# Moving two of six gate products and the rounding of x to GpSimd, and turning x earlier

### What does this kernel compute?

```python
def _act_fake_quant(x, clip_factor):
    scale = jax.nn.sigmoid(clip_factor) * jnp.max(jnp.abs(x)) / QMAX
    return jnp.clip(_ste_round(x / scale), -QMAX - 1.0, QMAX) * scale
...
xq = _act_fake_quant(x, clip_x[0])
gate = jnp.einsum('bsh,ih->bsi', xq, _weight_fake_quant(w_gate))
up = jnp.einsum('bsh,ih->bsi', xq, _weight_fake_quant(w_up))
h = _act_fake_quant(jax.nn.silu(gate) * up, clip_down[0])
return jnp.einsum('bsi,hi->bsh', h, _weight_fake_quant(w_down))
```

### What does the change do?

GpSimd now also rounds x (from the loaded tile, ahead of its clip), two pairs ahead, after its product of the second tile. The products of the second and fifth tile of a pair (numbers 1 and 4) move to GpSimd: ScalarE writes Silu of the gate to one tile of SBUF, then copies the scaled up product out of PSUM to another, which frees the banks, and GpSimd multiplies the two into h. VectorE keeps the other four products and all peaks. TensorE turns the next pair's x after the second tile in place of the fourth, and ScalarE copies it out ahead of the fourth tile's Silu in place of the sixth's.

```diff
--- before.py
+++ after.py
@@ -1236,11 +1236,15 @@
         PIECE = 2
         PIECES = -(-NI // PIECE)
         PT = 2 * T
+        POOLED = (1, 4)
+        TURN_AFTER = 1
         OWN_PAIRS = OWN // 2
         x = ring(XR, "x", [P, 2 * NT, D])
         xq = ring(XR, "xq", [P, 2 * NT, D])
         xT = ring(2, "xT", [P, ND, PT], BF16)
         si = ring(BANKS, "si", [P, PT])
+        sip = ring(2, "sip", [P, PT])
+        upp = ring(2, "upp", [P, PT])
         h = ring(2, "h", [P, NI, PT])
         parts = sb("parts", [P, PAIRS * PIECES])
         sg = sb("sg", [P, NI])
@@ -1264,10 +1268,21 @@
         s_gp = sem("gate_product")
         s_up = sem("up_product")
         s_si = sem("silu")
+        s_sip = sem("silu_for_pool")
+        s_upp = sem("up_for_pool")
         s_h = sem("h")
+        s_hp = sem("h_by_pool")
         s_pk = sem("peak_parts")
         block = ctx.enter_context(nc.Block())
         tiles = [(j, min(P, I - j * P)) for j in range(NI)]
+
+        def pooled(n):
+
+            return n // NI * len(POOLED) + sum(j < n % NI for j in POOLED)
+
+        def held(n):
+
+            return n - pooled(n)
 
         @block.sync
         def _(sp):
@@ -1279,7 +1294,8 @@
                              ).then_inc(s_x[i % XR], 16)
                 if XR <= i < OWN_PAIRS + XR:
                     store = i - XR
-                    sp.wait_ge(s_h, NI * (store + 1))
+                    sp.wait_ge(s_h, held(NI * (store + 1)))
+                    sp.wait_ge(s_hp, pooled(NI * (store + 1)))
                     for b in range(2):
                         sp.dma_start(hs[2 * store + b, :, :].rearrange("p (j t) -> p j t", j=NI),
                                      h[store % 2][:, :, b * T:(b + 1) * T]).then_inc(s_out[store % 2], 16)
@@ -1291,11 +1307,33 @@
             pool.memset(rounder[:, :], MAGIC).then_inc(s_z, 1)
             for p in range(2):
                 pool.memset(h[p][:, NI - 1, :], 0.0).then_inc(s_z, 1)
-            for i in range(PAIRS):
-
+            pool.wait_ge(s_sc, 1)
+
+            def clipped(i):
+                pool.wait_ge(s_x[i % XR], 16 * (i // XR + 1))
+                if i >= XR:
+                    pool.wait_ge(s_tr, ND * (i - XR + 1))
+                pool.tensor_scalar(xq[i % XR][:, :, :], x[i % XR][:, :, :], g[:, 2:3], MAGIC,
+                                   ALU.mult, ALU.add).then_inc(s_rd, 1)
                 pool.wait_ge(s_rd, i + 1)
                 pool.tensor_scalar(xq[i % XR][:, :, :], xq[i % XR][:, :, :], MAGIC + QMAX, MAGIC - QMAX - 1.0,
                                    ALU.min, ALU.max).then_inc(s_cl, 1)
+
+            for i in range(AHEAD):
+                clipped(i)
+            for i in range(PAIRS):
+                if 2 <= i < OWN_PAIRS + 2:
+                    pool.wait_ge(s_out[i % 2], 32 * (i // 2))
+                for j in POOLED:
+                    k = pooled(NI * i + j)
+                    if i >= 2:
+                        pool.wait_ge(s_pk, PIECES * (i - 2) + j // PIECE + 1)
+                    pool.wait_ge(s_sip, k + 1)
+                    pool.wait_ge(s_upp, k + 1)
+                    pool.tensor_tensor(h[i % 2][:, j, :], upp[k % 2][:, :], sip[k % 2][:, :],
+                                       ALU.mult).then_inc(s_hp, 1)
+                    if j == POOLED[0] and i + AHEAD < PAIRS:
+                        clipped(i + AHEAD)
 
         @block.scalar
         def _(act):
@@ -1303,36 +1341,34 @@
             act.wait_ge(s_sc, 1)
             act.wait_ge(s_z, 3)
 
-            def rounded(i):
-                act.wait_ge(s_x[i % XR], 16 * (i // XR + 1))
-
-                if i >= XR:
-                    act.wait_ge(s_tr, ND * (i - XR + 1))
-                act.activation(xq[i % XR][:, :, :], x[i % XR][:, :, :], ACT.Identity, bias=rounder[:, :],
-                               scale=g[:, 2:3]).then_inc(s_rd, 1)
-
             def integers(i):
                 for k in range(ND):
                     act.wait_ge(s_tr, ND * i + k + 1)
                     act.activation(xT[i % 2][:, k, :], tr[k][:, :], ACT.Identity,
                                    bias=K.magic[:, :]).then_inc(s_xT, 1)
 
-            for i in range(AHEAD):
-                rounded(i)
             integers(0)
             for i in range(PAIRS):
                 more = i + 1 < PAIRS
                 for j, m in tiles:
-                    if i + AHEAD < PAIRS and j == 1:
-                        rounded(i + AHEAD)
-                    if more and j == NI - 1:
+                    if more and j == TURN_AFTER + 2:
                         integers(i + 1)
                     n = NI * i + j
                     act.wait_ge(s_gp, n + 1)
-
-                    if n >= BANKS:
-                        act.wait_ge(s_h, n - BANKS + 1)
-                    act.activation(si[n % BANKS][0:m, :], gate[n % BANKS][0:m, :], ACT.Silu,
+                    if j in POOLED:
+                        k = pooled(n)
+                        if k >= 2:
+                            act.wait_ge(s_hp, k - 1)
+                        act.activation(sip[k % 2][:, :], gate[n % BANKS][:, :], ACT.Silu,
+                                       scale=sg[:, j:j + 1]).then_inc(s_sip, 1)
+                        act.wait_ge(s_up, n + 1)
+                        act.activation(upp[k % 2][:, :], up[n % BANKS][:, :], ACT.Copy,
+                                       scale=su[:, j:j + 1]).then_inc(s_upp, 1)
+                        continue
+                    k = held(n)
+                    if k >= BANKS:
+                        act.wait_ge(s_h, k - BANKS + 1)
+                    act.activation(si[k % BANKS][0:m, :], gate[n % BANKS][0:m, :], ACT.Silu,
                                    scale=sg[0:m, j:j + 1]).then_inc(s_si, 1)
 
         @block.vector
@@ -1364,7 +1400,8 @@
             def peak(i, piece):
                 j0, j1 = piece * PIECE, min(NI, (piece + 1) * PIECE)
                 part = i * PIECES + piece
-                dve.wait_ge(s_h, NI * i + j1)
+                dve.wait_ge(s_h, held(NI * i + j1))
+                dve.wait_ge(s_hp, pooled(NI * i + j1))
                 dve.tensor_reduce(parts[:, part:part + 1], h[i % 2][:, j0:j1, :], axis=mybir.AxisListType.XY,
                                   op=ALU.max, apply_absolute_value=True).then_inc(s_pk, 1)
 
@@ -1374,10 +1411,12 @@
                     dve.wait_ge(s_out[i % 2], 32 * (i // 2))
                 for j, m in tiles:
                     t = NI * i + j
-                    dve.wait_ge(s_up, t + 1)
-                    dve.wait_ge(s_si, t + 1)
-                    dve.scalar_tensor_tensor(h[i % 2][0:m, j, :], up[t % BANKS][0:m, :], su[0:m, j:j + 1],
-                                             si[t % BANKS][0:m, :], ALU.mult, ALU.mult).then_inc(s_h, 1)
+                    k = held(t)
+                    if j not in POOLED:
+                        dve.wait_ge(s_up, t + 1)
+                        dve.wait_ge(s_si, k + 1)
+                        dve.scalar_tensor_tensor(h[i % 2][0:m, j, :], up[t % BANKS][0:m, :], su[0:m, j:j + 1],
+                                                 si[k % BANKS][0:m, :], ALU.mult, ALU.mult).then_inc(s_h, 1)
                     if i and j % PIECE == 0:
                         peak(i - 1, j // PIECE)
             for piece in range(PIECES):
@@ -1409,13 +1448,17 @@
                         pe.wait_ge(s_xT, ND * (i + 1))
 
                     if n >= BANKS:
-                        pe.wait_ge(s_h, n - BANKS + 1)
+                        before = n - BANKS
+                        if before % NI in POOLED:
+                            pe.wait_ge(s_upp, pooled(before) + 1)
+                        else:
+                            pe.wait_ge(s_h, held(before) + 1)
                     for w, out, done in ((K.wg, gate, s_gp), (K.wu, up, s_up)):
                         for k in range(ND):
                             last = pe.matmul(out[n % BANKS][0:m, :], w[:, k, j * P:j * P + m], xT[i % 2][:, k, :],
                                              start=k == 0, stop=k == ND - 1)
                         last.then_inc(done, 1)
-                    if i + 1 < PAIRS and j == BANKS:
+                    if i + 1 < PAIRS and j == TURN_AFTER:
                         turn(i + 1)
```

### What did one profiled run look like?

How to read it: one execution, slowest core, us unless ns; L and a number is a source line. 1 busy time by engine, 2 the same in 40 slices (tenths; PEclk the granted TensorE clock), 3 DMA queues, 4 the chain that set the end, 5 groups by cost and what they waited for, 6 DMA issues and landing times. The chain is left out here.

```text
span 1861.8 us, 31574 instructions; the slowest of 8 cores (1849.9 to 1861.8 us)
## 1 busy us (share of the span) xinstructions
PE 1561.3 (84%) x10074; PEld 1200.3 (64%) x10074; DVE 1281.3 (69%) x3595; ACT 960.4 (52%) x2447; POOL 681.8 (37%) x1574
## 2 busy tenths in 40 slices
PE   4799999999999999999999588885477777766546
PEld 4588888888888888888887234442355555534445
DVE  3367777777777676777754599998366666536795
ACT  2455565555555565555545578885134444434241
POOL 2656556565656556565642111110311121100101
PEclk9899999999999999999999799998598999976777
DMA  4344435333333323333311452221100110001000
GB/s 109 101 118 124 131 94 118 82 95 82 103 86 87 103 74 99 80 94 85 100 52 34 138 160 75 69 68 40 44 8 22 42 51 7 7 12 37 23 23 23
DMA packets 222100, 135.01 MB, mean 73 GB/s; under 512 B 76104, under 2 KB 220656, under 8 KB 221936
## 3 DMA queue, kind: packets, MB, share of 16 engines
q1 hardware_dynamic: 220272, 132.14, 25.3%
q10 hardware_dynamic: 1664, 0.86, 0.2%
HBM read 92.58 MB, written 40.37 MB: 71 GB/s over the span
## 5 line engine op out<-in xcount | busy, mean ns | idle before, releaser
L1016 PE MATMUL a_f<-a_xT,a_Wqgv 128*128 128x256 f32 x768 | 179.0, 383 | 0.1
L1016 PEld LDWEIGHTS a_f<-a_xT,a_Wqgv 128*128 128x128 f32 x768 | 141.1, 190 | 23.1 <-issue 6.3
L753 DVE BATCH_NORM_STATS2 a_stats<-a_x 128x6 f32<-128x256 f32 x384 | 134.0, 412 | 21.7 <-DMA a_Wo<-in_L_attn_Wo 21.7
L1335 ACT ACTIVATE b_si<-b_g,b_sg 128x512 f32<-128x512 f32 x192 | 127.5, 683 | 41.2 <-PE b_g L1415 35.3
L1379 DVE SCALAR_TENSOR_TENSOR b_h<-b_u,b_su,b_si 128x512 f32<-128x512 f32 x192 | 134.0, 733 | 20.3 <-ACT b_si L1335 19.7
L1415 PE MATMUL b_g<-b_xT,k_wg 128*128 128x512 bf16 (+1 forms) x384 | 117.9, 389 | 30.7 <-ACT b_xT L1317 16.5
L448 POOL TENSOR_TENSOR a_rstd<-a_mv,a_lneps 128x4 f32<-128x4 f32 x96 | 19.3, 201 | 326.0 <-DVE a_mv L761 325.3
L483 POOL TENSOR_TENSOR a_Xb<-a_Xb,a_outer 32x14 f32<-32x14 f32 (+6 forms) x448 | 114.1, 255 | 35.1
L479 POOL TENSOR_TENSOR a_outer<-a_Xb,a_Gb 32x14 f32<-32x14 f32 (+6 forms) x448 | 112.2, 251 | 35.3
L1415 PE MATMUL b_u<-b_xT,k_wu 128*128 128x512 bf16 (+1 forms) x384 | 116.2, 385 | 0.0
L1368 DVE TENSOR_REDUCE b_parts<-b_h 128x1 f32<-128x1024 f32 x96 | 115.0, 1199 | 0.0
(11 more groups left out here) (373 smaller groups left out, 4251.4 us busy)
## 6 DMA issues: line engine op xcount, KB each, us to landing
a_x<-in_x SPq DMA_DIRECT2D x64, 256.0 KB, 4.4
a_xT<-in_xT SPq DMA_DIRECT2D x64, 256.0 KB, 5.0
xn_scratch<-a_xno SPq DMA_DIRECT2D x64, 256.0 KB, 2.2
b_x<-xn_scratch SPq DMA_DIRECT2D x32, 512.0 KB, 3.7
a_U_rows<-a_U SPq DMA_DIRECT2D x64, 128.0 KB
a_N<-a_N_rows SPq DMA_DIRECT2D x32, 256.0 KB, 3.0
a_M<-a_M_rows SPq DMA_DIRECT2D x32, 256.0 KB, 3.4
h_scratch<-b_h SPq DMA_DIRECT2D x8, 768.0 KB, 6.0
```

The lines of the kernel that those rows point to most:

```text
L753: dve.bn_stats(stats[n][p][:, t, :], x[s][:, t, :]).then_inc(s_st[n], 1)
L1016: last = pe.matmul(bank[:, at:at + T], Wqgv[:, m, k, :], xT[s][:, k, :], start=k == 0, stop=k == ND - 1)
L1335: act.activation(si[n % BANKS][0:m, :], gate[n % BANKS][0:m, :], ACT.Silu, scale=sg[0:m, j:j + 1]).then_inc(s_si, 1)
```

### How fast was the old version?

| what | value |
|---|---|
| median time of the runs | 1865.63 us (lowest 1864.11) |
| the profiled execution: its own time, its span on the slowest core | 1863.63 us, 1861.8 us |
| busy over the span: TensorE, VectorE, ScalarE, GpSimd | 84%, 69%, 52%, 37% |
| first and last product of the gate-and-up stage on TensorE start at | 1045.7 us, 1287.2 us |
| busy in 1060 to 1275 us (215 us): TensorE, VectorE, ScalarE, GpSimd | 187.24, 208.59, 172.71, 29.11 us |
| granted TensorE clock in 1060 to 1275 us | 0.99 |
| ScalarE's rounding waited there for the load of x | 8.6 us, 4 times |
| GpSimd: the clip of x, 128x1024 | 1040 ns each |
| GpSimd: a product or sum of two 128x512 f32 tiles in SBUF (line 458, attention) | 1262 ns each |
| ScalarE: Silu 128x512 from PSUM; a Copy 128x512 from PSUM (line 701, attention) | 685 ns; 586 ns each |
| ScalarE: the one table load of the stage | 1.28 us |

### What was expected?

The prediction took VectorE to bound the kernel before at 7.33 us per pair, then a loop of 6.5 us: 25 us saved over 32 pairs, plus some 2 us from fewer late loads of x, giving 1839 us, 1826 to 1852.

### What happened to the run time?

New time over old: 0.9871, so faster.

The changed kernel takes 1842.9 us in the median (1836.11 to 1846.58, four runs) against 1868.48 us for the kernel before, run beside it: a ratio of 0.9871, 95% interval 0.9841 to 0.99. It is faster by 1.3%, within 2%. One of the four runs of the kernel before fell in a slower state of the chip (2000.72 us) and is left out of the ratio; the median of the other three is 1865.63 us, 22.7 us above the changed kernel.

The account below looks back on a forecast made before the run.

Parts of the forecast that it names:

- a shorter way round the gate-and-up stage: Gate-and-up stage: each pair of batches takes 6.5 us in place of 7.33, saving 25 us over 32 pairs.
- fewer waits for x: First pairs of the stage: ScalarE no longer stands still for late loads of x (8.6 us), some 2 us saved.
- VectorE set the pace: Stage before the change: six products and three peaks back to back on VectorE, 7.33 us per pair; TensorE and ScalarE wait.
- a loop through the bank of the fourth tile: Changed stage: the next pair's first tile needs the fourth tile's bank; the way round takes 6.5 us, no engine alone limits.
- hand-overs: In the changed stage's 6.5 us per pair: about 0.15 us for passing work on, counted with the fourth tile's product.
- TensorE's own sum: TensorE in the changed stage: twelve half tiles of 0.43 us and the turn of 0.88 us, 6.0 us per pair.
- a gain of over 2%: Whole kernel: needs a pace under 6.2 us per pair, at the engines' own busy times; chance 0.1.
- The way to a slower kernel: ScalarE: PSUM copies and Silu each load an activation table, four per pair, about 160 us, near 2,030 us; slower: 0.02.

### Why was the prediction right, and where its sum was short?

1,839 us was forecast, 1,826 to 1,852, and 1842.9 measured. The forecast took 27 us off the 1865.63 us of the kernel before, 25 by a shorter way round the gate-and-up stage for each pair of batches and 2 by fewer waits for x. The stage lost 23 us on the mean of the cores: 20 and 3.

**What bounded the kernel before.** The prediction held that VectorE set the pace, with six products and three peaks back to back for 7.33 us a pair, and that TensorE and ScalarE waited for it. That was right: it was busy for 208.59 of 215 us, and when x was turned earlier, with all products left on VectorE, the pace stayed at 7.33 us and the total at 0.999 (0.9947 to 1.0032) of the kernel before.

**Why it is faster.** The main cause is the pace of the stage. With two of six products gone from VectorE a pair takes 6.70 us in place of 7.33, which is 20 of the 23 us that the stage lost. The whole of it took all three parts of the change. With the turn of x put back behind the fourth tile the pace was 7.45 us, no better than before, since the first tile of the next pair then waits for xT, the turned x, and ScalarE's copies of it out of PSUM (the xT copies) wait behind the fifth tile's Silu and copy. With the rounding of x put back on ScalarE that engine was full (177.37 of 185 us) at 6.96 us, and the stage 12 us longer. The prediction took the three together and didn't price them apart.

**What bounds it now.** The prediction said that no engine alone would set the pace but a loop through the bank of the fourth tile, on which the next pair's first tile waits. That was right: the busiest engine, TensorE, is at 93% and stands idle for 0.37 us in front of that tile in every pair, and when the xT copies and the second of the three peaks were both moved out of this loop, the same instructions ran at 6.30 us.

**The terms that were too small.** The prediction put the loop at 6.5 us, and it is 6.70, or 6 us more over 32 pairs; against 7.33 its 6.5 would have saved some 26 us, which it rounded to 25. The largest piece, 0.09 us, are hand-overs: 0.24 us (0.10 from the end of ScalarE's Silu to VectorE's product, 0.14 from the product's end to TensorE) where the sum had 0.15. Another 0.07 us is a way that the sum left out. It followed ScalarE only (Silu of the third tile, two xT copies, Silu of the fourth); the way by VectorE (product of the third tile, second peak, product of the fourth) is longer. The product of the fourth tile starts 1.13 us after that peak, which is as long as a peak held VectorE before, and 0.17 us after its Silu's end, where the product of the third tile starts 0.10 us after its own. With the xT copies moved behind that Silu, the Silu was ready 1.03 us ahead of its product, and the pace was still 6.70 us. The last 0.04 us are spread over the instructions of the way.

**TensorE's own sum.** The prediction put it at 6.0 us a pair and gave a gain of over 2%, with a loop under 6.2 us, a chance of 0.1. With both instructions moved out of the loop TensorE was busy for 110.00 of 110 us at 6.30 us a pair. Its steps into and out of the tile of 64 rows took 0.52 to 0.53 us each there, where the sum had 0.43 for every half tile. So with these instructions a pace under 6.2 us was hardly to be had by another order alone.

**The waits for x.** About 2 us were added for ScalarE no longer standing still for late loads. Beyond the 32 paces the stage had 12.2 us before and has 9.1 now; with the rounding back on ScalarE it had 12.7, so the move of the rounding is what gained here. The gain lies in the first seven pairs, which took 6.9 us beyond their pace before and take 3.0 now. It could have been larger: in these pairs VectorE now waits 4.1 us for the store of h, where it had waited 1.2 (means of the eight cores), which the prediction didn't foresee.

**The way to a slower kernel** was a load of ScalarE's activation table for every change between Copy and Silu, four a pair at 1.28 us each. The stage has one load, 1283 ns, among 192 Silu, 64 copies of up and 64 of xT. The Trainium skill, page "ScalarE: Activation LUTs", section "Table sets: the hidden batching unit", says that cheap functions such as copy and identity are in every table set; the trace agrees.

**What could have taken it back.** GpSimd is busy for 126.36 of 185 us beside VectorE, and both work in SBUF. VectorE's peak went from 1199 to 1206 ns and its product of 128 rows from 732 to 742 ns, about 1%, some 0.05 us a pair in all. That GpSimd's products cause even this is not shown: with the turn alone earlier, and no product on GpSimd, one core had 1209 and 742 ns. The Trainium skill, page "SBUF — State Buffer", section "Who interferes with whom", says that a VectorE instruction with at most one input in SBUF, outside the 2-port modes, does not contend with GpSimd; peak and product here have one tensor each there (the product's other tensor comes from PSUM), and the trace agrees to within this 1%.

What stays open: the total of the kernel with both moves (0.9822, 0.9729 to 0.9915) is not told apart from that of the changed kernel (0.9871); its shorter stage (213.7 against 223.5 us) is. Whether its 6.30 us are TensorE's own sum or the way by the fifth tile's copy isn't shown. Nor is the way by ScalarE alone, 6.63 us by the rows: with the second peak alone moved, another bank held the pace at 6.88 us.

### What carries over to other kernels?

When one engine is full and others wait, take work off it only after asking what the next way round is: here a third of the products gone from VectorE gave nothing while the next pair's operand was made late. Sum the loop from a buffer's use to its next use over every engine on the way, and over the instructions that merely stand in front in program order: here a peak that nothing on the way waited for held the loop up as long as two copies did. Moving such an instruction helped only where the place it went to wasn't in front of the next buffer's release (6.88 us), and where no second way of the same length remained (6.70 us). With both ways opened the pace fell to 6.30 us, and there TensorE was busy all the time.

### What did the runs show of the hardware?

The hand-over from a VectorE product to the matmul that needs its bank came in two sizes. In the changed kernel it was 0.14 us (1210.10 to 1210.24). In the kernel before it was about 0.06:

```profile
1253.03 1.39 DVE L1379 SCALAR_TENSOR_TENSOR b_h<-b_u,b_su,b_si 64x512 f32<-64x512 f32 x2
...
1253.82 0.60 PE L1415 MATMUL b_g<-b_xT,k_wg 128*128 128x512 bf16 x2 [0.28 <-DVE b_h L1379]
```

The first of these two products lasts 0.73 us, to 1253.76. Over the five kernels here in which a product released the first tile of a pair, the hand-over was 0.14 to 0.16 us; where it released the third tile (the kernel before) or the fifth (the turn alone earlier), 0.06. In the program the first tile's matmul has two waits in front of it, for xT and for the bank, and the others have one. That this sets the size wasn't tested.
